# Attention block on one core: two projections moved to steps 6 and 14 of the next image, the last softmax sums checked in place, two tiles of the last stage in halves

## The chip, the cores and the metric

One core of one Trainium2 chip runs the kernel. The metric is the device time of a run in microseconds (us): 196.03 us, the median of three runs (195.88 to 197.74). Engines: PE (TensorE; PEld is its weight load), DVE (VectorE), ACT (ScalarE), POOL (GpSimd) and SP (SyncE, which here only issues DMAs).

## The reference

The input x is 4 images of 256 channels by 32x32 = 1024 positions, in float32. It is group-normalised (32 groups). The first 128 channels of the result go through attention, the other 128 are added to x unchanged:

```
qkv  = w_qkv @ norm[:, :128]                      # 4 heads of 32 channels, N = 1024 positions
attn = softmax(q^T k / sqrt(32), over the keys)
o    = attn @ v                                   # heads side by side: 128 channels
y    = w_proj @ o
y    = (y - mean) * rsqrt(var + 1e-5) * gamma + beta   # mean and var over all 4 images and all positions
out[:, :128] = x[:, :128] + y;   out[:, 128:] = x[:, 128:] + norm[:, 128:]
```

Since `mean` and `var` run over all images, no attention channel of the output can be written before the last projection is done.

## The kernel before

**Tiles and steps.** An image `b` (0 to 3) has two tiles of 512 queries (`n` = 0, 1; tile number `f = 2b + n`), and each tile takes 8 key blocks of 128 keys. That makes 16 steps `g` in an image (tile `n = 0` in steps 0 to 7, `n = 1` in 8 to 15), and 64 steps `s = 16b + g` in all. The softmax is taken without its maximum: exp of the scaled scores, then a division by the sums.

**PE** runs all steps from one list written out by hand (L703 to L723). Iteration `s` holds `scores(s + 1)` (L652: 4 heads, into 4 banks of PSUM), then `weigh(s - 1)` (L668: probabilities times v, accumulated over 8 steps in the one bank `ps_o`), then at most one extra piece of work from the table `extra[s]` (L246 to L264): making v, q or k of the next image, the group means, a projection `project(f)` (L622, key "y"), or `sum_up` (L679, key "sums": sums of the probabilities over the keys, from `acc`). The other seven banks of PSUM form a ring (`turn`, `freed`): every score and every extra takes the next bank, and the first cut of the exponentials is two heads instead of one after a step with an extra.

**ACT** takes, in step order, the exponentials of step `s` (L457, two or three instructions, out of PSUM into a ring of 8 probability tiles), and behind them the copies out of PSUM: `take_o` (L430, the finished tile of `ps_o` to `o_raw`, behind the exponentials of steps 1 and 9), `take_y` (L442, the projected tile; also behind steps 1 and 9), `take_sums` (L437, behind steps 2 and 10). The first `weigh` of a tile overwrites `ps_o`, so it waits for `take_o` of the tile before (L664).

**DVE** adds the probabilities of a tile up into `acc` (L920), makes reciprocals of the sums (`invert`, L925 and L926), multiplies `o_raw` by them (`finish`, L934, in step 15 for `n = 0` and in step 7 of the next image for `n = 1`), and takes the statistics of each projected tile (`y_statistics`, L939).

**SP** turns the sums over (`turn_sums`, L310: `sums` to `sums_c`, 16 columns on each of 128 partitions), stores the reciprocals (L316) and spreads them over the partitions (L322). `finish` waits for that last DMA.

**The order before.** The projection of tile `n = 0` of an image stands in step 0 of the next image, that of `n = 1` in step 8. The last tile's sums are made by PE itself (L686), inverted on DVE (L1001), and multiplied into `o_last` (L1005). Then PE projects tile 6 (L622) and tile 7 (L747), DVE takes the statistics (L1008) and makes the factors `bn` (L1020 to L1032).

**The check of the sums.** Behind all this stands a check that all sums lie between 1e-15 and 1e15; if one does not, the whole attention is made again with maxima. Before, the last tile's sums go through `turn_sums` as well. POOL copies them beside the others (L375), compares (L378, L379) and multiplies (L381) in `in_range`, PE counts (L753), ACT makes the flag `with_max` (L515, L518), and every engine reads the flag and branches (`needs_maxima`, L213). In the runs here the sums are in range.

**The last stage.** ACT applies the factors to eight tiles of 512 columns (L542), DVE adds x (L1065), SP stores (L340).

Of the kernel before, what the change touches and what calls it, by code (L numbers as in the profile page):

```python
# [11 lines left out]
P = 128  # L12
# [8 lines left out]
V_LATER = (10, 11)  # L21
PIECES = 2
# [4 lines left out]
DMA = 16  # L27
# [6 lines left out]
def conv_attention(nc: bass.Bass, x, w_qkv, w_proj, gamma, beta, out):  # L34
# [15 lines left out]
    with ExitStack() as ctx:  # L50
# [39 lines left out]
        sums_all = sb("sums_all", [P, B * NH, SC])  # L90
# [7 lines left out]
        in_range = sb("in_range", [P, 3, B * NH * SC])  # L98
        bad = sb("bad", [1, B * NH * SC + 1])
# [50 lines left out]
        range_parts = sem("range_parts")  # L150
# [9 lines left out]
        range_known = sem("range_known")  # L160
        count_done = sem("count_done")
# [47 lines left out]

        def needs_maxima(eng):  # L210
# [26 lines left out]
        def v_taken(eng, b, n):  # L237
# [3 lines left out]
            else:  # L241
# [10 lines left out]
                 2 * STEPS + 6: ("means", 2, 1, means_taken, 4)}  # L252
        for b in range(B):
            f = b * NH
            if b:
                extra[b * STEPS] = ("y", b - 1, 0, y_ready, f - 1)
                extra[b * STEPS + 1] = ("sums", b - 1, 1, sums_taken, f)
                extra[b * STEPS + MC] = ("y", b - 1, 1, y_ready, f)
            extra[b * STEPS + MC + 1] = ("sums", b, 0, sums_taken, f + 1)
            if b < B - 1:  # L260
                for i, g in enumerate(qk_steps(b)):
                    extra[b * STEPS + g] = ("qk", b + 1, i, qk_by_act, 3 + b * 4 + (i + 1))
                for n, g in enumerate(v_steps(b)):
                    extra[b * STEPS + g] = ("v", b + 1, n, v_by_act, (b + 1) * NH + n)  # L264
# [17 lines left out]
        for what in (("last", 0, 0), ("last", 0, 1), ("y", B - 1, 0), ("y", B - 1, 1), ("count", 0, 0)):  # L282
            turn[what] = len(freed)
            freed.append(None)
# [7 lines left out]
        LAST_SUMS = [home("last", 0, i)[:, 0:BANK // PIECES] for i in range(PIECES)]  # L292

        @block.sync
        def _(sp):
            for q in range(2):
                cols = slice(q * QUARTER, (q + 1) * QUARTER)
                sp.dma_start(x_sb[:, 0, 0, cols], x_d[0, 0][:, cols]).then_inc(x_first[q], DMA)
            sp.dma_start(w_rows[:, 0:3, :], w_qkv.rearrange("(j o) c -> o j c", j=3)).then_inc(w_in, DMA)

            sp.wait_ge(x_first[1], DMA)
            for t in range(T):
                for b in range(B):
                    if t or b:
                        sp.dma_start(x_sb[:, t, b], x_d[b, t]).then_inc(x_in[t][b], DMA)

            def turn_sums(f):

                wait(sp, sums_taken, f + 1)
                sp.dma_start(sums_c[:, f % NH], sums[0:P:D]).then_inc(sums_in, DMA)  # L310

            def store_reciprocals(f):

                wait(sp, rec_done, f + 1)
                wait(sp, rec_in, f * DMA)
                sp.dma_start(rec_d.rearrange("h (i e) -> (h i) e", e=SC), rec_c[:, f % NH]).then_inc(rec_out, DMA)  # L316

            def spread_reciprocals(f):

                wait(sp, rec_out, (f + 1) * DMA)  # L320
                wait(sp, o_ready, f)
                sp.dma_start(rec[:], rec_d.unsqueeze(1).to_broadcast([HEADS, D, BANK])).then_inc(rec_in, DMA)  # L322

            for f in range(B * NH - 1):
                turn_sums(f)
                store_reciprocals(f)
                spread_reciprocals(f)
                if f >= 4:


                    wait(sp, rec_in, (f + 1) * DMA)
                    for b in ((f - 4,) if f < B * NH - 2 else (B - 2, B - 1)):
                        wait(sp, skip_done, b + 1)
                        sp.dma_start(out_d[b, 1], x_sb[:, 1, b]).then_inc(out_sent, DMA)
            turn_sums(B * NH - 1)
            for f in range(B * NH):
                b, n = divmod(f, NH)

                sp.wait_ge(res_ready, f + 1)
                sp.dma_start(out_d[b, 0][:, n * BANK:(n + 1) * BANK], y_sb[:, f, :]).then_inc(out_sent, DMA)  # L340
            sp.wait_ge(out_sent, (B + B * NH) * DMA)

        @block.gpsimd
        def _(pool):
# [29 lines left out]
            pool.wait_ge(sums_in, B * NH * DMA)  # L374
            nc.gpsimd.tensor_copy(sums_all[:, last_f], sums_c[:, last_f % NH]).then_inc(range_parts, 1)  # L375
            pool.wait_ge(range_parts, 1)
            flat = sums_all[:].rearrange("p f e -> p (f e)")
            nc.gpsimd.tensor_scalar(in_range[:, 0], flat, LEAST, None, ALU.is_ge).then_inc(range_parts, 1)  # L378
            nc.gpsimd.tensor_scalar(in_range[:, 1], flat, MOST, None, ALU.is_le).then_inc(range_parts, 1)  # L379
            pool.wait_ge(range_parts, 3)  # L380
            nc.gpsimd.tensor_tensor(in_range[:, 2], in_range[:, 0], in_range[:, 1], ALU.mult).then_inc(range_known, 1)  # L381
# [11 lines left out]
        def _(act):  # L393
# [76 lines left out]
            for b in range(B):  # L470
                f = b * NH
                for g in range(STEPS):
# [11 lines left out]
                    if b == 2 and g == 7:  # L484
                        take_means(2, 1)
                    if b and g == 1:
                        take_o(f - 1)
                        take_y(f - 2)
                    if b and g == 2:
                        take_sums(f - 1)  # L490
                    if g == MC + 1:
                        take_o(f)
                        if b:
                            take_y(f - 1)
                    if g == MC + 2:
                        take_sums(f)
# [13 lines left out]
            take_y(last_f - 1)  # L510
            act.wait_ge(stats_taken, 1)
            nc.scalar.copy(y_sb[:, last_f, :], home("y", B - 1, 1)).then_inc(y_ready, 1)

            act.wait_ge(count_done, 1)
            nc.scalar.activation(bad[:, 0:B * NH * SC], home("count", 0, 0)[0:1, 0:B * NH * SC], ACT.Sign, bias=1.0,  # L515
                                 scale=-1.0 / P, accum_out=bad[:, B * NH * SC:]).then_inc(bad_known, 1)
            act.wait_ge(bad_known, 1)
            nc.scalar.activation(with_max[:], bad[:, B * NH * SC:], ACT.Sign).then_inc(flag_ready, 1)  # L518
# [22 lines left out]
            for f in range(B * NH):  # L541
                nc.scalar.activation(y_sb[:, f, :], y_sb[:, f, :], ACT.Identity, bias=bn[:, 7:8],  # L542
# [3 lines left out]
        def _(pe):  # L546
# [252 lines left out]
        def _(dve):  # L799
# [157 lines left out]
            for b in range(B):  # L957
                f = b * NH
                for g in range(STEPS):
# [28 lines left out]
                    if b == 2 and g == 7:  # L988
# [99 lines left out]
```

## Time and profile before

| what | value |
|---|---|
| median of the runs | 196.03 us |
| the profiled execution: its own time | 196.21 us |
| its span, first to last instruction | 194.5 us |
| busy in the span: PE, DVE, ACT, POOL | 178.1, 167.2, 155.6, 9.0 us |
| mean granted TensorE clock | 0.972 of full speed |

The profiled execution took 1.7 us more than its span, and 0.18 us more than the median. A busy share is a mean over stages with different limits. A matmul in float32 is two instructions in the trace. Start times count from the start of the span. In a row of the timeline the number in brackets is the idle time of the engine just before, with what ended it.

### The profile page before, as it was taken

What the parts mean: (1) busy time and instruction counts of PE and PEld (TensorE: products, weight loads), DVE (VectorE), ACT (ScalarE), POOL (GpSimd) and SP (SyncE); (2) the same over time, 40 slices, a digit from 0 to 9 for tenths busy, and PEclk for the clock granted to TensorE, in tenths of its full rate; (3) what the DMA queues carried; (4) which work ended last, traced back from release to release, by engine and by line L of the source; (5) the groups of instructions that cost most, each with busy time, mean ns of one, the idle gap of its engine ahead of it and who ended that gap; (6) DMA issues with size and microseconds to landing.
All of it is one profiled execution on the core that took longest, in us unless ns stands there. A gap on an engine that the chain in (4) does not pass through costs nothing.

```text
span 194.5 us, 5104 instructions
## 1 busy us (share of the span) xinstructions
PE 178.1 (92%) x2172; PEld 51.6 (27%) x2172; DVE 167.2 (86%) x172; ACT 155.6 (80%) x211; POOL 9.0 (5%) x21
## 2 busy tenths in 40 slices
PE   7999999999999999999999999999899989999200
PEld 7824322223322221242222221241121212132100
DVE  2569999879999999597998986999998979986774
ACT  2158889989899898988898988989988997992383
POOL 4100050000000000000000002000000000000400
PEclk9999999999999999999999999999999999999855
DMA  5891000000100010000100010001300022015037
GB/s 161 302 408 53 0 0 3 0 5 13 50 0 5 0 30 29 0 5 5 54 3 2 3 56 0 6 4 37 127 3 2 7 85 80 2 48 225 3 136 301
DMA packets 7155, 10.95 MB, mean 56 GB/s; under 512 B 2780, under 2 KB 3804, under 8 KB 7132
## 3 DMA queue, kind: packets, MB, share of 16 engines
q1 hardware_dynamic: 6412, 10.28, 14.5%
q10 hardware_dynamic: 720, 0.33, 0.6%
q8 instruction: 18, 0.29, 0.6%
q14 instruction: 5, 0.04, 0.1%
HBM read 6.29 MB, written 4.25 MB: 54 GB/s over the span
## 4 chain that ended last, share of the span: by engine, by line
PE 62%; DVE 18%; DMA 8%; issue 6%; ACT 3%; POOL 1%; ACTq 0%; DVEq 0%; POOLq 0%
PE banks L652 24%; PE banks L668 20%; DVE acc L920 9%; PE banks L587 5%; DMA rec<-rec_d 5%; DVE y_sb L1065 3%; PE banks L558 3%; DMA rec_d<-rec_c 2%; PE banks L612 2%; PE banks L679 2%; PE banks L599 2%; PE banks L622 2%; ACT probs L457 2%; DVE x_sb L894 1%; DVE y_stats L939 1%
## 5 line engine op out<-in xcount | busy, mean ns | idle before, releaser
L457 ACT ACTIVATE probs<-banks 128x1024 f32<-128x1024 f32 (+2 forms) x148 | 125.4, 908 | 18.7 <-PE banks L652 16.7
L920 DVE TENSOR_TENSOR acc<-acc,probs 128x2048 f32<-128x2048 f32 x46 | 105.1, 2284 | 6.3 <-ACT probs L457 5.8
L652 PE MATMUL banks<-qk 32*64 32x512 f32 x1024 | 71.3, 612 | 0.0
L668 PE MATMUL banks<-probs,v_T 128*32 128x512 f32 x512 | 67.8, 604 | 0.0
L652 PEld LDWEIGHTS banks<-qk 32*64 32x64 f32 x1024 | 15.0, 129 | 45.2 <-ACT probs L457 34.9
L668 PEld LDWEIGHTS banks<-probs,v_T 128*32 128x32 f32 x512 | 10.4, 108 | 50.9 <-ACT probs L457 28.4
L920 DVE TENSOR_TENSOR acc<-probs 128x2048 f32<-128x2048 f32 x8 | 18.3, 2282 | 4.2 <-ACT probs L457 4.2
L587 PE MATMUL banks<-xn,w_T 128*32 128x512 f32 x96 | 12.5, 592 | 0.0
L368 POOL TENSOR_TENSOR r<-g_var,half 128x1 f32<-128x1 f32 (+2 forms) x3 | 4.5, 1486 | 113.1 <-DVE g_var L867 113.1
L813 DVE BATCH_NORM_STATS2 stats<-x_sb 128x6 f32<-128x512 f32 x14 | 9.0, 682 | 0.0
L622 PE MATMUL banks<-o_n,w_T 128*32 128x512 f32 x56 | 7.3, 595 | 1.5 <-DVE o_n L934 1.5
L612 PEld LDWEIGHTS banks<-w_T,xn 128*32 128x32 f32 x256 | 7.2, 110 | 5.1 <-issue 4.2
L612 PE MATMUL banks<-w_T,xn 128*32 128x128 f32 x256 | 8.5, 273 | 0.1
L934 DVE TENSOR_TENSOR o_n<-o_raw,rec 128x512 f32<-128x512 f32 x7 | 4.8, 686 | 3.5 <-DMA rec<-rec_d 3.4
L558 PE MATMUL banks<-busy 128*128 128x128 f32 x36 | 6.8, 363 | 1.0 <-POOL busy L345 1.0
L679 PE MATMUL banks<-acc,ones 128*32 128x512 f32 x56 | 7.3, 592 | 0.0
L408 ACT COPY qk<-banks 128x512 f32<-128x512 f32 x12 | 7.2, 597 | 0.0
L1065 DVE TENSOR_TENSOR y_sb<-y_sb,x_sb 128x512 f32<-128x512 f32 x8 | 5.5, 692 | 1.5 <-ACT y_sb L542 1.4
L542 ACT ACTIVATE y_sb<-y_sb,bn 128x512 f32<-128x512 f32 x8 | 5.7, 799 | 1.3 <-DVE bn L1032 1.3
L558 PEld LDWEIGHTS banks<-busy 128*128 128x128 f32 x36 | 6.3, 269 | 1.0 <-POOL busy L345 1.0
L442 ACT COPY y_sb<-banks 128x512 f32<-128x512 f32 x7 | 4.2, 606 | 1.3 <-PE banks L622 1.3
L587 PEld LDWEIGHTS banks<-xn,w_T 128*32 128x32 f32 x96 | 3.1, 110 | 7.2 <-issue 6.9
(83 smaller groups left out, 77.6 us busy)
## 6 DMA issues: line engine op xcount, KB each, us to landing
x_sb<-in_x SPq DMA_DIRECT2D x7, 512.0 KB, 7.3
out<-x_sb SPq DMA_DIRECT2D x4, 512.0 KB, 2.7
out<-y_sb SPq DMA_DIRECT2D x8, 256.0 KB, 2.1
rec<-rec_d SPq DMA_DIRECT2D x7, 256.0 KB
x_sb<-in_x ACTq DMA_DIRECT2D x2, 128.0 KB, 3.2
x_sb<-in_x SPq DMA_DIRECT2D x2, 128.0 KB, 3.0
w_rows<-in_L_conv_w_qkv SPq DMA_DIRECT2D x1, 192.0 KB, 3.2
sums_c<-sums SPq DMA_DIRECT2D x8, 8.0 KB
```

Of the source, the lines that this page charges most:

```text
L408: nc.scalar.copy(qk[:, b % 2, j, n * BANK:(n + 1) * BANK], home("qk", b, i)).then_inc(qk_by_act, 1)
L457: nc.scalar.activation(probs[:, s % RING, h:h + len(at)], banks[:, at[0]:at[-1] + 1], ACT.Exp, scale=SCALE).then_inc(exp_done, 1)
L558: nc.tensor.matmul(banks[:, 0, 0:P], busy[:], busy[:], start=True, stop=True)
L587: made = nc.tensor.matmul(dst[strip], w_T[:, j, strip], xn[:, n * BANK:(n + 1) * BANK], start=True, stop=True)
L612: made = nc.tensor.matmul(dst[strip, i * P:(i + 1) * P], xn[:, keys], w_T[:, 2, :], start=True, stop=True)
L622: made = nc.tensor.matmul(dst[strip], w_T[:, 3, strip], o_n[:], start=True, stop=True)
L652: made = nc.tensor.matmul(banks[wide, into[h]], qk[rows, b % 2, 1, keys], qk[rows, b % 2, 0, n * BANK:(n + 1) * BANK], start=True, stop=True)
L668: made = nc.tensor.matmul(ps_o[rows], v_T[:, b % 2, m, rows], probs[:, s % RING, h], start=(m == 0), stop=(m == MC - 1))
L679: made = nc.tensor.matmul(dst[h * D:(h + 1) * D], ones[:], acc[:, n, h], start=True, stop=True)
L813: made = nc.vector.bn_stats(stats[:, i, n, :], x_sb[:, t, b, n * BANK:(n + 1) * BANK])
L920: nc.vector.tensor_tensor(acc[:, n], old, probs[:, s % RING], ALU.add).then_inc(add_done, 1)
L1065: nc.vector.tensor_tensor(y_sb[:, f, :], y_sb[:, f, :], x_sb[:, 0, b, n * BANK:(n + 1) * BANK], ALU.add)\
```

## The change

- The projections of an image's tiles stand in steps 6 and 14 of the next image (6 and 12 in the last image) instead of steps 0 and 8; `take_y` follows one step later, and so do the statistics of the projected tile. The second group-mean product of the third normalisation moves from step 38 to 39, and what depends on it by one step. In the last image `invert` of its first tile comes one step earlier.
- The last tile's sums no longer go through `turn_sums`. POOL compares the first seven tiles' sums (112 columns) as soon as they are there, and the last tile's sums in place, in two halves of 256 columns, each against both bounds; the product of the two comparisons goes. PE counts both comparisons by accumulating two matmuls: once for the seven tiles, and once for each half of the last. Two of these counts stand ahead of `project(6)`, the third behind it and ahead of the last projection. ACT makes two sign sums and the flag out of them, with the copy of the last projected tile between.
- In the last stage tiles 0 and 7 are done in halves of 256 columns by ACT, DVE and SP.

```diff
+Y_STEPS = (6, 14)
+Y_STEPS_LAST = (6, 12)
...
-                 2 * STEPS + 6: ("means", 2, 1, means_taken, 4)}
+                 2 * STEPS + 7: ("means", 2, 1, means_taken, 4)}
         for b in range(B):
             f = b * NH
             if b:
-                extra[b * STEPS] = ("y", b - 1, 0, y_ready, f - 1)
                 extra[b * STEPS + 1] = ("sums", b - 1, 1, sums_taken, f)
-                extra[b * STEPS + MC] = ("y", b - 1, 1, y_ready, f)
+                extra[b * STEPS + y_steps(b)[0]] = ("y", b - 1, 0, y_ready, f - 1)
+                extra[b * STEPS + y_steps(b)[1]] = ("y", b - 1, 1, y_ready, f)
...
+        HALVES = [slice(i * BANK // 2, (i + 1) * BANK // 2) for i in range(2)]
+        STORES = [(f, cols) for f in range(B * NH) for cols in (HALVES if f in (0, last_f) else [slice(0, BANK)])]
...
# SP
-            turn_sums(B * NH - 1)
-            for f in range(B * NH):
+            for i, (f, cols) in enumerate(STORES):
...
# POOL
             pool.wait_ge(rec_done, last_f)
-            pool.wait_ge(sums_in, B * NH * DMA)
-            nc.gpsimd.tensor_copy(sums_all[:, last_f], sums_c[:, last_f % NH]).then_inc(range_parts, 1)
...
-            nc.gpsimd.tensor_tensor(in_range[:, 2], in_range[:, 0], in_range[:, 1], ALU.mult).then_inc(range_known, 1)
+            nc.gpsimd.tensor_scalar(in_range[:, 0], flat, LEAST, None, ALU.is_ge)
+            nc.gpsimd.tensor_scalar(in_range[:, 1], flat, MOST, None, ALU.is_le).then_inc(range_known, 1)
+            for i, copied in ((1, last_sums_second), (0, sums_taken)):
+                pool.wait_ge(copied, 1 if i else last_f + 1)
+                nc.gpsimd.tensor_scalar(in_range_last[:, i, 0], sums[:, LAST_COLS[i]], LEAST, None, ALU.is_ge)
+                nc.gpsimd.tensor_scalar(in_range_last[:, i, 1], sums[:, LAST_COLS[i]], MOST, None, ALU.is_le)\
+                    .then_inc(range_last, 1)
...
# ACT
                     if b and g == 1:
                         take_o(f - 1)
-                        take_y(f - 2)
+                    if b and g - 1 in y_steps(b):
+                        take_y(f - 2 + y_steps(b).index(g - 1))
...
                     if g == MC + 1:
                         take_o(f)
-                        if b:
-                            take_y(f - 1)
...
             take_y(last_f - 1)
+            act.wait_ge(count_done, 1)
+            nc.scalar.activation(bad[:, 0:EARLY], ..., ACT.Sign, ..., accum_out=bad[:, EARLY:]).then_inc(bad_known, 1)
+            act.wait_ge(count_done, 1 + PIECES)
+            nc.scalar.activation(bad_last[:, 0:BANK], ..., ACT.Sign, ..., accum_out=bad_last[:, BANK:]).then_inc(bad_known, 1)
             act.wait_ge(stats_taken, 1)
             nc.scalar.copy(y_sb[:, last_f, :], home("y", B - 1, 1)).then_inc(y_ready, 1)
...
+            act.wait_ge(bad_known, 2)
+            nc.scalar.activation(with_max[:], bad_last[:, BANK:], ACT.Sign, bias=bad[:, EARLY:]).then_inc(flag_ready, 1)
...
-            for f in range(B * NH):
-                nc.scalar.activation(y_sb[:, f, :], y_sb[:, f, :], ACT.Identity, bias=bn[:, 7:8],
+            for f, cols in STORES:
+                nc.scalar.activation(y_sb[:, f, cols], y_sb[:, f, cols], ACT.Identity, bias=bn[:, 7:8],
                                      scale=bn[:, 6:7]).then_inc(ybn_ready, 1)
...
# PE, behind the last weigh
+            pe.wait_ge(range_known, 1)
+            bank_free("count", 0, 0)
+            for j in range(2):
+                made = nc.tensor.matmul(home("count", 0, 0)[0:1, 0:EARLY], ones[:, 0:1], in_range[:, j],
+                                        start=(j == 0), stop=(j == 1))
+            made.then_inc(count_done, 1)
+            def count_last(i):
+                pe.wait_ge(range_last, 1 if i else PIECES)
+                for j in range(2):
+                    made = nc.tensor.matmul(home("count", 0, 1)[0:1, LAST_COLS[i]], ones[:, 0:1], in_range_last[:, i, j],
+                                            start=(j == 0), stop=(j == 1))
+                made.then_inc(count_done, 1)
+            bank_free("count", 0, 1)
+            count_last(1)
             project(last_f - 1)
+            count_last(0)
             bank_free("y", B - 1, 1)
...
-            pe.wait_ge(range_known, 1)
-            bank_free("count", 0, 0)
-            nc.tensor.matmul(home("count", 0, 0)[0:1, 0:B * NH * SC], ones[:, 0:1], in_range[:, 2], start=True,
-                             stop=True).then_inc(count_done, 1)
...
# DVE
                     if b and g == 3:
-                        y_statistics(f - 2)
                         invert(f - 1)
-                    if b and g == MC + 2:
-                        y_statistics(f - 1)
-                    if g == MC + 3:
+                    if b and g - 1 in y_steps(b):
+                        y_statistics(f - 2 + y_steps(b).index(g - 1))
+                    if g == MC + (2 if b == B - 1 else 3):
                         invert(f)
...
-            for f in range(B * NH):
-                b, n = divmod(f, NH)
-                dve.wait_ge(ybn_ready, f + 1)
-                nc.vector.tensor_tensor(y_sb[:, f, :], y_sb[:, f, :], x_sb[:, 0, b, n * BANK:(n + 1) * BANK], ALU.add)\
+            for i, (f, cols) in enumerate(STORES):
+                dve.wait_ge(ybn_ready, i + 1)
+                nc.vector.tensor_tensor(y_sb[:, f, cols], y_sb[:, f, cols], of_x(f, cols), ALU.add)\
                     .then_inc(res_ready, 1)
```

## Rows read from the trace of the kernel before

**Rows 1.** Page: the chain that ended last, shares of the span

```profile
PE 62%; DVE 18%; DMA 8%; issue 6%; ACT 3%; POOL 1%; ACTq 0%; DVEq 0%; POOLq 0%
```

**Rows 2.** Busy time by stretch: length, then busy us of each engine, clock, DMA

```profile
95.00:117.00 22.00, 22.00 (x258) 5.01 (x242) 19.96 (x19) 19.59 (x27) 0.00 (x0) 1.00 0.05 15
```

**Rows 3.** Timeline (start us, length us, engine, line), image 2 begins, steps 31 to 34

```profile
94.63 1.11 PE L652 MATMUL banks<-qk 32*64 32x512 f32 x16
...
96.67 1.11 PE L652 MATMUL banks<-qk 32*64 32x512 f32 x16
...
99.57 1.11 PE L652 MATMUL banks<-qk 32*64 32x512 f32 x16
99.72 0.59 ACT L430 COPY o_raw<-banks 128x512 f32<-128x512 f32 x1
...
100.61 1.06 PE L668 MATMUL banks<-probs,v_T 128*32 128x512 f32 x8
```

**Rows 4.** Timeline, image 1, second tile begins, steps 25 and 26

```profile
76.35 1.11 PE L652 MATMUL banks<-qk 32*64 32x512 f32 x16
...
79.45 0.60 ACT L430 COPY o_raw<-banks 128x512 f32<-128x512 f32 x1
```

**Rows 5.** Timeline, image 3, where its two tiles begin

```profile
138.28 1.11 PE L652 MATMUL banks<-qk 32*64 32x512 f32 x16
...
140.22 0.68 DVE L934 TENSOR_TENSOR o_n<-o_raw,rec 128x512 f32<-128x512 f32 x1
...
141.04 1.06 PE L622 MATMUL banks<-o_n,w_T 128*32 128x512 f32 x8 [0.66 <-DVE o_n L934]
...
142.04 1.11 PE L652 MATMUL banks<-qk 32*64 32x512 f32 x16
...
157.18 1.11 PE L652 MATMUL banks<-qk 32*64 32x512 f32 x16
...
161.11 1.11 PE L652 MATMUL banks<-qk 32*64 32x512 f32 x16
```

**Rows 6.** Timeline, the last sums to the last stage

```profile
175.38 1.07 PE L686 MATMUL banks<-probs,ones 128*32 128x256 f32 x16
...
177.13 3.36 DVE L1001 RECIPROCAL rec_last<-banks 128x256 f32<-128x256 f32 x2
...
178.84 1.04 PE L622 MATMUL banks<-o_n,w_T 128*32 128x512 f32 x8
...
180.92 1.07 PE L747 MATMUL banks<-o_last,w_T 128*32 128x256 f32 x16 [1.03 <-DVE o_last L1005]
...
181.58 0.54 POOL L378 TENSOR_SCALAR in_range<-sums_all 128x128 f32<-128x128 f32 x1
...
184.72 0.22 DVE L1032 SCALAR_TENSOR_TENSOR bn<-bn,gb 128x1 f32<-128x1 f32 x1
185.48 5.75 ACT L542 ACTIVATE y_sb<-y_sb,bn 128x512 f32<-128x512 f32 x8 [1.26 <-DVE bn L1032]
186.33 5.63 DVE L1065 TENSOR_TENSOR y_sb<-y_sb,x_sb 128x512 f32<-128x512 f32 x8 [1.39 <-ACT y_sb L542]
```

**Rows 7.** The flag's line: queue instructions, ns min/median/max, first and last start

```profile
L213 ACTq TENSOR_LOAD <-with_max x1: 471/471/471, 184.3 to 184.3; - x1
...
L213 DVEq TENSOR_LOAD <-with_max x1: 542/542/542, 184.7 to 184.7; - x1
```

**Rows 8.** DMA issues: xcount, KB each, median us from issue to landing

```profile
out<-y_sb SPq DMA_DIRECT2D x8, 256.0 KB, 2.1
...
rec_d<-rec_c SPq DMA_DIRECT2D x7, 8.0 KB, 1.4
```

**Rows 9.** Timeline of POOL, then of DVE, image 0

```profile
25.36 2.89 POOL L368 TENSOR_TENSOR r<-g_var,half 128x3 f32<-128x3 f32 x1 [17.25 <-DVE g_var L867]
...
25.24 4.62 DVE L920 TENSOR_TENSOR acc<-acc,probs 128x2048 f32<-128x2048 f32 x2
```

**Rows 10.** Timeline of POOL, image 2

```profile
119.78 1.01 POOL L368 TENSOR_TENSOR r<-g_var,half 128x4 f32<-128x4 f32 x1 [91.53 <-DVE g_var L867]
```

More of the change, by code:

```diff
@@ L89, in conv_attention @@
         sums_c = sb("sums_c", [P, NH, SC])
-        sums_all = sb("sums_all", [P, B * NH, SC])
+        sums_all = sb("sums_all", [P, B * NH - 1, SC])
         rec_c = sb("rec_c", [P, NH, SC])
@@ L97, in conv_attention @@
         rec_last = sb("rec_last", [P, BANK])
-        in_range = sb("in_range", [P, 3, B * NH * SC])
-        bad = sb("bad", [1, B * NH * SC + 1])
+        EARLY = (B * NH - 1) * SC
+        in_range = sb("in_range", [P, 2, EARLY])
+        in_range_last = sb("in_range_last", [P, PIECES, 2, BANK // PIECES])
+        bad = sb("bad", [1, EARLY + 1])
+        bad_last = sb("bad_last", [1, BANK + 1])
         with_max = sb("with_max", [1, 1], I32)
@@ L149, in conv_attention @@
         bad_known = sem("bad_known")
-        range_parts = sem("range_parts")
         sums_in = sem("sums_in")
@@ L160, in conv_attention @@
         range_known = sem("range_known")
+        range_last = sem("range_last")
         count_done = sem("count_done")
@@ L208, in v_steps, with y_steps @@
             return V_FIRST if b == 0 else V_LATER
+        def y_steps(b):
+            return Y_STEPS_LAST if b == B - 1 else Y_STEPS
         def needs_maxima(eng):
@@ L281, in conv_attention @@
                 freed.append(what[3:])
-        for what in (("last", 0, 0), ("last", 0, 1), ("y", B - 1, 0), ("y", B - 1, 1), ("count", 0, 0)):
+        for what in (("last", 0, 0), ("last", 0, 1), ("y", B - 1, 0), ("y", B - 1, 1), ("count", 0, 0), ("count", 0, 1)):
             turn[what] = len(freed)
@@ L292, in conv_attention, with of_x @@
         LAST_SUMS = [home("last", 0, i)[:, 0:BANK // PIECES] for i in range(PIECES)]
+        HALVES = [slice(i * BANK // 2, (i + 1) * BANK // 2) for i in range(2)]
+        STORES = [(f, cols) for f in range(B * NH) for cols in (HALVES if f in (0, last_f) else [slice(0, BANK)])]
+        def of_x(f, cols):
+            b, n = divmod(f, NH)
+            return x_sb[:, 0, b, n * BANK + cols.start:n * BANK + cols.stop]
         @block.sync
@@ L334, in _ @@
                         sp.dma_start(out_d[b, 1], x_sb[:, 1, b]).then_inc(out_sent, DMA)
-            turn_sums(B * NH - 1)
-            for f in range(B * NH):
+            for i, (f, cols) in enumerate(STORES):
                 b, n = divmod(f, NH)
-                sp.wait_ge(res_ready, f + 1)
-                sp.dma_start(out_d[b, 0][:, n * BANK:(n + 1) * BANK], y_sb[:, f, :]).then_inc(out_sent, DMA)
-            sp.wait_ge(out_sent, (B + B * NH) * DMA)
+                sp.wait_ge(res_ready, i + 1)
+                sp.dma_start(out_d[b, 0][:, n * BANK + cols.start:n * BANK + cols.stop], y_sb[:, f, cols])\
+                    .then_inc(out_sent, DMA)
+            sp.wait_ge(out_sent, (B + len(STORES)) * DMA)
         @block.gpsimd
@@ L483, in _ @@
                         take_means(2, 0)
-                    if b == 2 and g == 7:
+                    if b == 2 and g == 8:
                         take_means(2, 1)
@@ L510, in _ @@
             take_y(last_f - 1)
+            act.wait_ge(count_done, 1)
+            nc.scalar.activation(bad[:, 0:EARLY], home("count", 0, 0)[0:1, 0:EARLY], ACT.Sign, bias=1.0,
+                                 scale=-0.5 / P, accum_out=bad[:, EARLY:]).then_inc(bad_known, 1)
+            act.wait_ge(count_done, 1 + PIECES)
+            nc.scalar.activation(bad_last[:, 0:BANK], home("count", 0, 1)[0:1, 0:BANK], ACT.Sign, bias=1.0,
+                                 scale=-0.5 / P, accum_out=bad_last[:, BANK:]).then_inc(bad_known, 1)
             act.wait_ge(stats_taken, 1)
             nc.scalar.copy(y_sb[:, last_f, :], home("y", B - 1, 1)).then_inc(y_ready, 1)
[L514 to L518, printed above, removed]
+            act.wait_ge(bad_known, 2)
+            nc.scalar.activation(with_max[:], bad_last[:, BANK:], ACT.Sign, bias=bad[:, EARLY:]).then_inc(flag_ready, 1)
             with act.If(needs_maxima(act)):
@@ L987, in _ @@
                         group_deviations(2)
-                    if b == 2 and g == 7:
+                    if b == 2 and g == 8:
                         group_variances(2)
```

4 lines of the change are left out of this document (removed).

## The prediction

> **What bounds the kernel now.** I read the chain of waits first: 62% of the span lies on PE [rows 1]. Its length alone does not say where PE is short of time, so next came the busy times by stretch: from 95 to 117 us PE is busy for all 22.00 us, with DVE and ACT each idle for some 2 us [rows 2]. There everything that PE does counts in full, and every new gap in it is lost. Then the timeline, at the places from which projections go. In images 1 and 2 PE passes them without a gap: a step takes 96.67 - 94.63 = 2.04 us, a step with a projection 99.57 - 96.67 = 2.90, so a projection costs 0.86 [rows 3]. Only in image 3 does PE wait for `o_n`: the same two steps take 142.04 - 138.28 = 3.76 and 161.11 - 157.18 = 3.93 [rows 5], 0.86 and 1.03 more than undisturbed. Last the end: DVE's reciprocals, PE's last projection, statistics, factors, flag, last stage [rows 6].
>
> **Projections out of steps 0 and 8.** *What goes:* the two waits of image 3, 0.86 + 1.03 = 1.89 us. In images 1 and 2 nothing goes, since the projections are only moved and PE still has all of them to do.
>
> *What comes:* the projection was the cover of another wait. The first `weigh` of a tile waits for the copy `o_raw`, which ACT makes behind the exponentials of the same step. In image 2 that copy ends 99.72 + 0.59 = 100.31, which is 3.64 us after the start of that step's scores at 96.67; `weigh` starts at 100.61, only 0.30 later [rows 3]. Without the projection, PE stands before that `weigh` after one step and one set of scores: 2.04 + (100.61 - 99.57) = 3.08 us after 96.67. From the end of a copy on another engine to the start of a matmul I take 141.04 - 140.90 = 0.14 [rows 5]. So PE waits 3.64 + 0.14 - 3.08 = **0.70 us**. At the second tile of image 1 the copy ends 79.45 + 0.60 - 76.35 = 3.70 after the scores start [rows 4]: 0.76. That step's exponentials are three instructions; by the plan of the PSUM ring after the change, all three images have three there and two or three in the first tile. There are six such places (steps 1 and 9 of images 1 to 3), and no other extra lies in step 0 or 8. Together 3 x 0.70 + 3 x 0.76 = 4.38 us. Each could lie between 0.56 (no handover) and 0.90 (the longest copy, plus the handover as long again); the value is nearest to the rows themselves.
>
> `take_y` leaves ACT's steps 1 and 9 along with it, but it stands behind `take_o` there and so does not bring the copy forward. The next statistics on DVE move with it, and `finish` of steps 7 and 15 now stands close behind the projection that frees `o_n`; DVE has idle time there, and its sums are needed later than it gives them. Some three exponentials fewer on ACT cost and give nothing, as ACT is not what PE waits for elsewhere. Net on PE: 4.38 - 1.89 = **+2.49 us** by the last sums.
>
> **Counts ahead of the last projection.** PE now counts 2 x 112 + 4 x 256 = 1248 columns before the last projection. A projection moves 512 columns in 0.86 us, side by side in four strips, so a column costs 1.68 ns and the counts 2.10 us. The cover: before, PE was done with projection 6 at 178.84 + 0.86 = 179.70 and the last one began at 180.92 [rows 6], 1.22 us later, held by the reciprocals. The reciprocals started at 177.13 behind `finish`, and come earlier relative to PE now, so they are not what is late next; the statistics L1008 are. Net 2.10 - 1.22 = **+0.88 us**.
>
> The waits added in front of the counts: no trace shows a comparison of 256 columns. 128 columns took 0.54 [rows 6]; twice as many take between 0.54 and 1.07. In the old clock: last sums 175.38 + 1.07 = 176.45, ACT's copy at most 0.60 [rows 4], two comparisons until 178.1 to 179.2; PE comes at 178.84 + 0.37 = 179.2. The second pair ends at 179.2 to 181.4, PE comes at 180.9. So between nothing and 0.5 us; I take nothing, since fixed cost makes the larger comparison less than double. Behind the waiting count stands the last projection, and behind that the whole end.
>
> **The flag.** Before, it was the flag that ACT waited for: bn was ready at 184.72 + 0.22 = 184.94 and ACT began at 185.48 [rows 6], 1.2 us after its load of the flag at 184.3 [rows 7]. Now the flag comes about a copy after the last statistics and is no longer late by much. But DVE reads the flag too, behind its own factors: its load starts at 184.7 and takes 0.54 against ACT's 0.47 [rows 7], so with ACT's 1.2 DVE cannot begin the last stage before about 186.0 to 186.1; it began at 186.33. Gain 0.25 us (from nothing to 0.8, if only ACT's first half tile of about 0.5 counted).
>
> **Halves.** DVE's eight adds took 5.63 us [rows 6], 0.70 each; six of these and four halves at an estimated 0.37 make about 5.71: +0.08. The first half saves nothing beyond the 0.25, as DVE's branch ends last. The last store falls from 256 KB (2.1 us to landing) towards 8 KB (1.4) [rows 8]: between nothing and 0.7; I take 0.2, as half the bytes are nearer to the first row.
>
> **The sum:** +2.49 + 0.88 - 0.25 + 0.08 - 0.20 = +3.0 us on the profiled execution's 196.21, so 199.2. The median shown is 0.18 lower, so I forecast **199.0**.
>
> **POOL beside DVE.** A power of 3 columns took 2.89 us while DVE added [rows 9], one of 4 columns 1.01 where DVE was mostly idle [rows 10]: POOL can be held for some 1.9 us. The two adds beside it took 4.62 together, no more than 2.31 each [rows 9], so DVE lost nothing. The Trainium skill, "SBUF — State Buffer", section "Who interferes with whom", has the two share a port that the instruction that starts first keeps whole, when DVE has two inputs in SBUF and POOL reads there. By that rule the comparisons of the first seven tiles could also hold up the adds of the last tile, where POOL starts first, while the last tile's comparisons would be free, as the reciprocals beside them read PSUM.
>
> **Rivals.** *No new wait* (0.16): ACT gives `o_raw` in time. For it: PE never waited there before. Against: the distance 3.64 is a chain of scores, exponentials and copy, in order on ACT. With a wait of w at each of the six places the whole is 6w - 1.89 + 0.88 - 0.37 = 6w - 1.38; it turns at w = 0.23. At w = 0 it gives 196.03 - 1.38 = 194.6, or up to 195.6 if DVE's adds, which end last in part of image 3, give back 1 us. *POOL too late for PE* (0.06): a held comparison makes the count, and the last projection behind it, 1.9 us later, less 0.3 of slack: 200.6. Against: in that stretch DVE works on PSUM. *Early comparisons against the adds* (0.06): two of up to 0.54 on DVE's way to the last sums: 200.1. Against: rows 9. It is the one that the port rule above would bring. *My forecast* (0.72): six waits near 0.7, the counts in front of the last projection.
>
> **The numbers.** 1% is about what a measurement of this kernel can tell from no change: faster is under 194.07, slower over 197.99. The six waits at 0.56 and the cheaper ends of store and branch give 196.03 + 3.36 - 1.38 - 1.05 = 197.0, their upper ends with the comparisons' 0.5 give 196.03 + 5.4 - 1.38 + 0.45 + 0.5 = 201.0; both ends at once are unlikely. The range 197.4 to 200.4 leaves out the first rival, the far ends, and part of the second: about 2 in 10. Slower: 0.63 of the forecast and 0.12 of the two middle rivals, 0.75. The same: 0.09 of the forecast and 0.10 of the first rival, 0.19. Faster: 0.06, where the first rival meets the cheap ends.
>
> **What would show it.** Right: in the timeline `weigh` of steps 16, 24, 32, 40, 48 and 56 starts 0.1 to 0.2 us after `o_raw` ends, with an idle PE of 0.5 to 0.8 ahead of it, and no wait for `o_n`; the last projection follows the third count without a gap; the third L686 starts some 2.5 us later than 175.38, L1008 some 3.4 later than before; the first add of the last stage comes 1.1 to 1.2 us after bn. Wrong: `weigh` starts well after `o_raw`; PE idle ahead of the last projection; a clock below full in the images.

## The result, and the profile after

The changed kernel takes 199.89 us in the median of its runs (199.02 to 200.91, 4 runs), the kernel before, run beside it, 196.18: a ratio of 1.0162, 95% interval [1.0106, 1.0218]. The change makes the kernel slower.

The profiled execution of after took 199.02 us, with a span of 197.2 against 194.5. The clock granted to TensorE is no part of it: 0.977 of full speed after, 0.972 before. Spans are compared from the first group of scores on in everything that follows, because the start-up varies between profiled executions, whatever the kernel (the last section). Before, the first scores start at 11.27, so 183.23 us of the span lie behind them; after, they start at 11.17, and 186.03 lie behind. **The loss is 2.80 us**, and it falls in two places. A time "from the first scores" has this start taken off.

The timeline of PE and of ACT after, at the first `weigh` of a tile (start, us, engine, line, operation, out<-in, shapes; in brackets the idle time just before and what ended it):

```profile
54.78 1.11 PE L672 MATMUL banks<-qk 32*64 32x512 f32 x16
...
56.82 1.11 PE L672 MATMUL banks<-qk 32*64 32x512 f32 x16
...
57.82 0.59 ACT L448 COPY o_raw<-banks 128x512 f32<-128x512 f32 x1
58.51 1.06 PE L688 MATMUL banks<-probs,v_T 128*32 128x512 f32 x8 [0.58 <-issue]
...
79.94 0.59 ACT L448 COPY o_raw<-banks 128x512 f32<-128x512 f32 x1
80.59 1.06 PE L688 MATMUL banks<-probs,v_T 128*32 128x512 f32 x8 [0.54 <-ACT o_raw L448]
...
159.43 1.11 PE L672 MATMUL banks<-qk 32*64 32x512 f32 x16
...
161.47 1.11 PE L672 MATMUL banks<-qk 32*64 32x512 f32 x16
162.52 0.61 ACT L448 COPY o_raw<-banks 128x512 f32<-128x512 f32 x1
163.18 1.06 PE L688 MATMUL banks<-probs,v_T 128*32 128x512 f32 x8 [0.60 <-ACT o_raw L448]
```

Undisturbed, `weigh` starts 1.04 us after the scores in front of it. Here it starts 58.51 - 56.82 = 1.69 after them, 0.65 late, and 0.10 after the copy `o_raw` ends. All six places (first and second tile of images 1 to 3) show it, each 0.05 to 0.11 after its copy. They are late by 0.65, 0.61, 0.65, 0.66, 0.66 and 0.67, together 3.90. What [rows 5] showed before, PE waiting for `o_n` ahead of a projection, is gone: no projection has idle time in front of it. Net, the third group of last sums (the "third sums" below) starts 177.27 - 11.17 = 166.10 from the first scores instead of 175.38 - 11.27 = 164.11 [rows 6]: **+1.99**.

The second place is the tail. The same view, from the last sums on:

```profile
177.27 1.07 PE L706 MATMUL banks<-probs,ones 128*32 128x256 f32 x16
...
177.98 3.37 DVE L1034 RECIPROCAL rec_last<-banks 128x256 f32<-128x256 f32 x2 [1.54 <-PE banks L706]
...
180.55 0.85 POOL L397 TENSOR_SCALAR in_range_last<-sums 128x256 f32<-128x256 f32 x1
...
180.73 0.55 PE L766 MATMUL banks<-in_range,ones 128*1 128x112 f32 x4
...
182.84 0.81 PE L774 MATMUL banks<-in_range_last,ones 128*1 128x256 f32 x3
...
183.28 0.42 PE L786 MATMUL banks<-o_last,w_T 128*32 128x256 f32 x3
...
183.52 1.21 PE L786 MATMUL banks<-o_last,w_T 128*32 128x256 f32 x13
...
184.82 0.70 DVE L1041 BATCH_NORM_STATS2 y_stats<-banks 128x6 f32<-128x512 f32 x1 [0.36 <-PE banks L786]
...
187.50 0.22 DVE L1065 SCALAR_TENSOR_TENSOR bn<-bn,gb 128x1 f32<-128x1 f32 x1
187.75 6.31 ACT L562 ACTIVATE y_sb<-y_sb,bn 128x256 f32<-128x256 f32 x10 [1.43 <-DVE bn L1065]
188.62 0.76 DVE L1097 TENSOR_TENSOR y_sb<-y_sb,x_sb 128x256 f32<-128x256 f32 x2 [0.91 <-ACT y_sb L562]
...
189.58 4.93 DVE L1097 TENSOR_TENSOR y_sb<-y_sb,x_sb 128x512 f32<-128x512 f32 x8 [0.20 <-ACT y_sb L562]
```

Before, PE waited 1.03 us for `o_last` ahead of the last projection [rows 6]. After, it begins at 183.28, beside the last matmuls of the third count (so its row is split in two), and no idle time stands in front of it: the counts fill the place, and more. The last statistics start 7.55 us behind the third sums instead of 182.05 - 175.38 = 6.67: **+0.88**. The first addition follows `bn` after 188.62 - 187.72 = 0.90 instead of 186.33 - 184.94 = 1.39: -0.49. The additions with their waits last 5.89 instead of 5.63: +0.26. From the last addition to the end of the span it is 2.69 instead of 2.54: +0.15. Sum: 1.99 + 0.88 - 0.49 + 0.26 + 0.15 = 2.79, of 2.80 (spans are read to 0.1).

On the page, the shares of the chain that ended last tell the same in one line; PE was 62% of it before [rows 1]:

```profile
PE 83%; DVE 5%; ACT 4%; issue 3%; DMA 2%; POOL 1%; ACTq 0%; SPq 0%; DVEq 0%
```

DVE's additions of `probs` and the two DMAs of the reciprocals, which were 9%, 5% and 2% of the chain before, are no longer among its named parts. PE is 83% of it, so a wait or a matmul added there counts.

### The profile page after: what moved, and what is told of

It is laid out like the page before. It is cut to its first block, busy times and chain, and to the rows that moved or that the text cites. A ratio compares the mean times of both kernels' runs of the same rounds, so it can differ in the third digit from the quotient of the medians.

```text
span 197.2 us, 5130 instructions
## 1 busy us (share of the span) xinstructions
PE 178.7 (91%) x2182; PEld 52.5 (27%) x2182; DVE 168.0 (85%) x174; ACT 156.4 (79%) x212; POOL 13.5 (7%) x23
## 4 chain that ended last, share of the span: by engine, by line
PE 83%; DVE 5%; ACT 4%; issue 3%; DMA 2%; POOL 1%; ACTq 0%; SPq 0%; DVEq 0%
PE banks L672 32%; PE banks L688 30%; PE banks L607 5%; PE banks L642 3%; PE banks L632 3%; PE banks L699 3%; ACT probs L475 3%; DVE y_sb L1097 2%; PE banks L619 2%; DMA x_sb<-in_x 2%; PE banks L706 2%; ACT o_raw L448 1%; PE banks L594 1%; PE banks L774 1%; ACT y_sb L562 1%
## 5 line engine op out<-in xcount | busy, mean ns | idle before, releaser
L562 ACT ACTIVATE y_sb<-y_sb,bn 128x512 f32<-128x512 f32 (+1 forms) x10 | 6.3, 714 | 1.4 <-DVE bn L1065 1.4
L578 PE MATMUL banks<-busy 128*128 128x128 f32 x36 | 6.1, 333 | 1.0 <-POOL busy L362 1.0
L1097 DVE TENSOR_TENSOR y_sb<-y_sb,x_sb 128x512 f32<-128x512 f32 (+1 forms) x10 | 5.6, 584 | 1.2 <-ACT y_sb L562 1.1
L973 DVE BATCH_NORM_STATS2 y_stats<-y_sb 128x6 f32<-128x512 f32 x7 | 4.8, 688 | 1.8 <-ACT y_sb L460 1.8
L578 PEld LDWEIGHTS banks<-busy 128*128 128x128 f32 x36 | 5.6, 244 | 1.0 <-POOL busy L362 1.0
```

Of the source, the lines that this page charges most:

```text
L562: nc.scalar.activation(y_sb[:, f, cols], y_sb[:, f, cols], ACT.Identity, bias=bn[:, 7:8], scale=bn[:, 6:7]).then_inc(ybn_ready, 1)
L578: nc.tensor.matmul(banks[:, 0, 0:P], busy[:], busy[:], start=True, stop=True)
L1097: nc.vector.tensor_tensor(y_sb[:, f, cols], y_sb[:, f, cols], of_x(f, cols), ALU.add)\
```

## The experiments

Each table row is one kernel's profiled execution, and its median with the ratio to the kernel before run beside it. "Third sums" and "first addition" are counted from the first scores.

| kernel | third sums | first addition | rest of the span from the first scores | median, us (runs) | ratio, 95% interval |
|---|---|---|---|---|---|
| before | 164.11 | 175.06 | 183.23 | | |
| after | 166.10 | 177.45 | 186.03 | 199.89 (4) | 1.0162 [1.0106, 1.0218] |
| e1, moves only | 166.10 | 175.74 | 183.89 | 196.76 (10) | 1.0051 [1.0018, 1.0084] |
| e2, tail only | 163.87 | 175.23 | 183.84 | 196.76 (10) | 1.0048 [1.0011, 1.0085] |
| e3, more matmuls in the gap | 166.10 | 177.46 | 186.07 | 200.36 (4) | 1.0232 [1.0175, 1.0289] |
| e4, early copy | 163.62 | 174.97 | 183.53 | 196.47 (10) | 1.0037 [1.0013, 1.0061] |
| e5, moves in the last image only | 163.87 | 175.23 | 183.78 | 196.87 (10) | 1.0032 [0.9992, 1.0073] |
| e6, counts behind | 166.11 | 176.50 | 185.45 | 198.20 (4) | 1.0110 [1.0035, 1.0185] |
| e7, whole tiles | 166.11 | 177.46 | 185.61 | 198.69 (4) | 1.0134 [1.0065, 1.0203] |
| e8, combined | 163.20 | 173.80 | 181.93 | 195.57 (10) | 0.9969 [0.9931, 1.0006] |
| e9, e8 again | 163.20 | 173.80 | 181.98 | 194.84 (12) | 0.9947 [0.9913, 0.9980] |

**e1, the moved projections alone.** Everything else is as before.

```diff
-                extra[b * STEPS] = ("y", b - 1, 0, y_ready, f - 1)
-                extra[b * STEPS + MC] = ("y", b - 1, 1, y_ready, f)
+                extra[b * STEPS + y_steps(b)[0]] = ("y", b - 1, 0, y_ready, f - 1)
+                extra[b * STEPS + y_steps(b)[1]] = ("y", b - 1, 1, y_ready, f)
```

> The kernel before with the moved projections alone (steps 6 and 14, 6 and 12 in the last image); the check of the sums and the last stage are as before. My theory: six waits of 0.61 to 0.67 us for o_raw come, 1.89 us of waits for o_n go, so the third L686 group starts 1.9 us later than 175.38. Behind it part of that is given back, because the reciprocals no longer wait for o_n: they start at 178.0 instead of 177.13. Sum +0.9 us: span 195.4, time 196.9 to 197.1. Rival (the moves carry the whole loss, the tail costs nothing): span 197.2, time 199.0. Rival (the moves cost nothing): span 194.5.

**e2, the tail alone.** The projections stay in steps 0 and 8, with their copies and statistics.

```diff
-Y_STEPS = (6, 14)
-Y_STEPS_LAST = (6, 12)
+Y_STEPS = (0, 8)
+Y_STEPS_LAST = (0, 8)
```

> The changed kernel with the projections back in steps 0 and 8, everything that goes with them as before; the check in place, the counts and the halves stay. My theory: no wait for o_raw, two for o_n; the third L686 group starts at 175.4; the counts push the last projection from 180.9 to about 181.6, bn from 184.94 to 185.8, and the last stage is as long as in the changed kernel: span 195.3, time 196.9 to 197.2. Rival (the moves carry the whole loss): span 194.5 or less, time 196.0. Rival (the tail carries it): span 197, time 199.

Measured, from the first scores: e1 +0.66, e2 +0.61 against before. Together that is 1.27, and the whole change costs 2.80. The two do not add up, and the tail of e1 shows why:

```profile
178.02 3.37 DVE L1005 RECIPROCAL rec_last<-banks 128x256 f32<-128x256 f32 x2 [1.54 <-PE banks L691]
...
180.77 1.04 PE L627 MATMUL banks<-o_n,w_T 128*32 128x512 f32 x8
...
181.81 1.07 PE L752 MATMUL banks<-o_last,w_T 128*32 128x256 f32 x16
```

The third sums of e1 come 1.99 later than before, exactly as in after. But the reciprocals come only 178.02 - 11.21 - (177.13 - 11.27) = 0.95 later, since before they stood behind `finish`, which waited for a DMA. PE's idle time between projection 6 (ending 180.77 + 0.86 = 181.63) and the last one (181.81) has shrunk from 1.22 to 0.18. So the stall of [rows 6] took up 1.04 of the loss, of which 0.82 reaches the last statistics (e1 needs 5.85 from the third sums to them, before 6.67): they start at 183.16 behind those of tile 6, which keep DVE busy from 182.55 on. In e2 the counts take up that same stall: 7.55, +0.88, the figure of after. The 1.22 us cover either part, but only once. And in e1 as in e2 the flag is no longer what ends last: the first addition follows `bn` 0.49 and 0.48 sooner than before, a gain that after has once too. Shared stall 0.82, shared gain 0.49, and 0.24 by which the third sums of e2 come earlier than before, make 1.55 where 1.27 and 2.80 lie 1.53 apart.

The 0.24 lies in one wait, that for `o_n` at the second tile of image 3 (before, then e2):

```profile
160.12 1.06 PE L622 MATMUL banks<-o_n,w_T 128*32 128x512 f32 x8 [0.83 <-DVE o_n L934]
```

```profile
161.37 1.07 PE L643 MATMUL banks<-o_n,w_T 128*32 128x512 f32 x8 [0.59 <-DVE o_n L969]
```

In both, DVE stands idle for this `o_n` until the DMA of the spread reciprocals has landed (1.15 us before, 0.92 in e2), and in e2 it starts 0.24 sooner. So a wait for `o_n` can differ by some 0.2 between executions of the same order of steps, and the 1.89 taken away is known no better than that.

e2 bears on a rival too. Its early comparisons on POOL lie beside DVE's additions of `probs`:

```profile
170.97 4.56 DVE L955 TENSOR_TENSOR acc<-acc,probs 128x2048 f32<-128x2048 f32 x2
171.14 2.41 POOL L392 TENSOR_SCALAR in_range<-sums_all 128x112 f32<-128x112 f32 x1 [48.87 <-DVE rec_c L961]
```

The comparison of 112 columns, which took 0.50 us in after where DVE had just been idle, takes 2.41 here, while DVE's two additions last 4.56 together, 2.28 each, as everywhere. In after POOL started first, 0.24 us ahead of an addition:

```profile
168.06 0.50 POOL L392 TENSOR_SCALAR in_range<-sums_all 128x112 f32<-128x112 f32 x1 [45.30 <-DVE rec_c L960]
...
168.30 2.29 DVE L954 TENSOR_TENSOR acc<-acc,probs 128x2048 f32<-128x2048 f32 x1 [0.33 <-ACT probs L475]
...
168.53 2.41 POOL L393 TENSOR_SCALAR in_range<-sums_all 128x112 f32<-128x112 f32 x1
```

Even there the addition lasts 2.29. The Trainium skill, "SBUF — State Buffer", section "Who interferes with whom", gives the shared port to the instruction that starts first. The second comparison, behind a running addition, agrees; the first one, which should have held the addition for up to 0.26 us, held nothing that the trace shows.

**e3, more work in the gap.** If PE really stands still for the copy, matmuls put there are free. In the steps with the wait, ahead of the real scores, PE makes four more of 256 columns into the same banks, which the real ones overwrite.

```diff
+                if b and g in (2, MC + 2):
+                    for h in range(HEADS):
+                        ...
+                        nc.tensor.matmul(banks[0:P // 2, into[h], 0:BANK // 2], qk[rows, b % 2, 1, m * P:m * P + P // 2],
+                                         qk[rows, b % 2, 0, n * BANK:n * BANK + BANK // 2], start=True, stop=True)
```

> The changed kernel with more work for PE and no more of anything else: in steps 2 and 10 of images 1 to 3 the scores of the first 64 keys and the first 256 columns are made twice, 0.43 us of matmul in each of six places, between the weigh of the step before and the first weigh of the tile. My theory: PE stands 0.6 us idle there, waiting for the copy o_raw, so the extra work is free: weigh starts at the same distance from the scores before, the idle time falls to 0.2, time 198.8 to 199.4. Rival (PE has no slack, the loss is work and not a wait): 6 x 0.43 = 2.6 us more, time 201.6.

```profile
103.03 1.06 PE L693 MATMUL banks<-probs,v_T 128*32 128x512 f32 x8 [0.18 <-issue]
...
164.65 1.06 PE L693 MATMUL banks<-probs,v_T 128*32 128x512 f32 x8 [0.20 <-ACT o_raw L448]
```

The idle time ahead of `weigh` falls from 0.58 and 0.60 to 0.18 and 0.20, and from the first scores the span grows by 0.04 for 6 x 0.43 = 2.58 us of added matmuls. They are free: PE waits for something else there. The median, 200.36, says no more, as its interval overlaps that of after and the profiled execution began its scores 1.46 us later.

**e4, the awaited copy earlier.** ACT makes `take_o` inside the exponentials of steps 1 and 9, after two of the four heads, instead of behind them.

```diff
+            early = {1, 2} if o_inside(s) else set()
+            cuts = sorted({0, first, HEADS} | early | {h for h in range(1, HEADS) if (at + h) % BANKS == 0})
...
+                    if h == 2 and o_inside(s):
+                        take_o(s // MC - 1)
```

> The changed kernel with the copy o_raw brought forward on ACT in images 1 to 3: in steps 1 and 9 it stands between the exponentials of the second and the third head instead of behind all four (cuts after the first and second head there). PE's order is that of the changed kernel. My theory: the copy ends some 0.7 to 0.8 us earlier, so the six waits of PE, 3.9 us, all but go; of this DVE's adds give back about 1 us in the last image, so the third L686 group starts at 173.4 to 174.6 instead of 177.27; span 193.3 to 194.7, time 195.0 to 196.5. Rival (ACT's later exponentials hold the next scores as long): no gain, time 199.0.

```profile
56.71 1.11 PE L680 MATMUL banks<-qk 32*64 32x512 f32 x16
...
56.87 0.60 ACT L454 COPY o_raw<-banks 128x512 f32<-128x512 f32 x1
...
57.76 1.07 PE L696 MATMUL banks<-probs,v_T 128*32 128x512 f32 x8
...
142.99 1.07 PE L707 MATMUL banks<-acc,ones 128*32 128x512 f32 x8 [0.51 <-DVE acc L962]
```

Now the copy ends at 57.47, `weigh` starts 1.05 after the scores, and of the six waits 0.19 is left at one place. The gain over after is 2.50 us, and not 3.90: 0.51 and 0.23 of idle time appear at `sum_up` in the last image, where PE waits for DVE's `acc`. Counted from scores to scores, these two steps take 143.99 - 140.11 = 3.88 and 162.46 - 159.13 = 3.33 instead of 2.90, and the 0.98 + 0.43 = 1.41 is what is missing; about 1 was expected. So the copy is the cause of the six waits, and DVE's additions are the next bound in the last image.

**e5, the moves in the last image alone.** Images 1 and 2 keep steps 0 and 8, so four of the six waits should go.

```diff
-Y_STEPS = (6, 14)
+Y_STEPS = (0, 8)
```

(`take_y` stands behind `take_o`, as before.)

> The changed kernel with the projections moved in the last image alone (6 and 12); in images 1 and 2 they stand in steps 0 and 8, where they cover the copy o_raw. Spans are given from the first group of scores (before 183.2, changed 186.0 us), since the stage ahead of it differs from run to run by up to 1.6 us whatever the kernel. My theory: four of the six waits go, 0.61 to 0.66 us each, 2.55 us in all; two of 0.66 stay in the last image: 183.5 us, time 196.2 to 196.8. Rival (PE has slack in images 1 and 2 and the waits cost only in the last image): 186.0, time 199.

Two waits stay, both in the last image (0.58 and 0.60 of idle time), with 0.17 for `acc`. The gain over after is 2.25, 0.3 short of the 2.55 expected. The missing part lies in the first of the two steps: from scores to scores it takes 144.25 - 140.33 = 3.92, where it takes 3.55 in after. The waits go with the places, less what DVE takes back.

**e6, the counts of the last tile behind the last projection**, with ACT's copy of the last tile ahead of the sign sums.

```diff
-            count_last(1)
-            count_last(0)
             ... (the last projection)
+            bank_free("count", 0, 1)
+            count_last(1)
+            count_last(0)
```

> The changed kernel with the counts of the last tile's sums behind the last projection (the count of the first seven tiles stays ahead of projection 6), and ACT's copy of the last projected tile ahead of its sign sums. My theory: the last projection starts 1.5 us earlier, bn with it; now the flag ends last: two counts, one sign sum, the flag and 1.25 us of branch put ACT's first instruction of the last stage some 0.8 us earlier than in the changed kernel. From the first scores 185.2 us, time 198.2. Rival (the reciprocals or POOL hold the last projection, the counts are covered): 186.0, time 199.

```profile
181.70 1.19 PE L783 MATMUL banks<-o_last,w_T 128*32 128x256 f32 x16
...
182.73 1.89 PE L774 MATMUL banks<-in_range_last,ones 128*1 128x256 f32 x8
...
185.37 0.29 ACT L538 ACTIVATE with_max<-bad_last,bad 1x1 int32<-1x1 f32 x1
...
186.92 6.31 ACT L562 ACTIVATE y_sb<-y_sb,bn 128x256 f32<-128x256 f32 x10 [1.26 <-DVE bn L1066]
```

The last projection starts 1.46 earlier than in after (183.28 - 11.17 against 181.70 - 11.05), but the first addition only 0.95 earlier: the flag, at 185.37 + 0.29 = 185.66, is again what ACT waits for. ACT begins 1.26 behind it, as before the change, where the flag was ready at 184.22 and ACT began at 185.48 [rows 6]. From the first scores the whole comes 0.58 earlier: the halves begin sooner behind ACT (187.55 - 186.92 = 0.63, in after 0.87), but then wait for it, so that the additions last 6.14 instead of 5.89.

**e7, whole tiles in the last stage.**

```diff
-        STORES = [(f, cols) for f in range(B * NH) for cols in (HALVES if f in (0, last_f) else [slice(0, BANK)])]
+        STORES = [(f, cols) for f in range(B * NH) for cols in [slice(0, BANK)]]
```

> The changed kernel with the last stage in eight whole tiles. My theory: the halves give nothing at the start, because DVE's own branch lets it begin 0.9 us after bn in any case, and lose a little after it, since the first whole tile behind two halves leaves ACT later: whole tiles from bn to the end 9.1 us instead of 9.5, so 185.6 us from the first scores, 0.4 less than the changed kernel. Rival (the halves bring what they look like, half a tile at each end, 0.3 to 0.6 us): 186.4.

```profile
187.68 5.76 ACT L562 ACTIVATE y_sb<-y_sb,bn 128x512 f32<-128x512 f32 x8 [1.44 <-DVE bn L1065]
...
188.55 5.61 DVE L1097 TENSOR_TENSOR y_sb<-y_sb,x_sb 128x512 f32<-128x512 f32 x8 [0.91 <-ACT y_sb L562]
```

The first addition comes at 188.55 - 11.09 = 177.46, in after at 177.45: the first half saves nothing. The halves cost 186.03 - 185.61 = 0.42: 0.28 in the additions (5.89 against 5.61; a half takes 0.42 where a whole tile takes 0.69, and the first whole one waits 0.20 for ACT) and the rest behind the last addition. The ratios' intervals of e7 and after overlap; the difference rests on the profiles.

**e8, what helped, together:** moves in the last image alone (e5), the early copy only there (e4), counts behind (e6), whole tiles (e7).

```diff
-Y_STEPS = (6, 14)
+Y_STEPS = (0, 8)
...
+            return bool(b == B - 1) and g in (1, MC + 1)
...
(and the edits of e4, e6 and e7)
```

> What the runs so far point to: projections in steps 0 and 8 in images 1 and 2, in 6 and 12 in the last image with o_raw copied inside the exponentials there; the last tile's counts behind the last projection; whole tiles. My theory: against the kernel before the waits for o_n, 1.9 us, go and waits for DVE's adds of about 0.9 come, and the flag needs no DMA, which puts ACT's first instruction of the last stage about 1 us earlier: 182.3 us from the first scores against 183.2, time 0.5% under the kernel before. Rival (DVE's adds and the flag give all of it back): 183.2, no difference.

```profile
143.20 1.07 PE L707 MATMUL banks<-acc,ones 128*32 128x512 f32 x8 [0.51 <-DVE acc L963]
...
179.01 1.19 PE L791 MATMUL banks<-o_last,w_T 128*32 128x256 f32 x16
...
184.22 5.75 ACT L570 ACTIVATE y_sb<-y_sb,bn 128x512 f32<-128x512 f32 x8 [1.25 <-DVE bn L1074]
...
185.07 5.63 DVE L1106 TENSOR_TENSOR y_sb<-y_sb,x_sb 128x512 f32<-128x512 f32 x8 [1.48 <-ACT y_sb L570]
```

The third sums come 0.91 earlier than before, the first addition 1.26 earlier, the end 1.30 earlier. The 0.91 comes from one of the two places in image 3. In its first tile the step takes 144.20 - 140.27 = 3.93 from scores to scores, 1.03 more than undisturbed, half of it the wait for `acc` shown; e5, without the early copy, has 3.92 there, and before it cost 0.86. There the move loses 0.17 and the early copy gives nothing. In the second tile the step takes 162.24 - 159.34 = 2.90, with no wait, where e5 takes 3.57 and before lost 1.03. The median was 0.9969 of before, with an interval that just held 1, so it ran once more:

> The same kernel as e8_combo once more, for its interval. If the gain of 1.30 us from the first scores on is real, the ratio to the kernel before is again below 1, about 0.993 to 0.997 (194.7 to 195.5 against 196.0), and the first addition comes again within 0.3 us of 185.07 - 11.27 = 173.80 us behind the first scores. If that gain was chance, the ratio lies at 1.000 and the first addition at 175.0 or later behind the first scores, as in the kernel before.

The ratio is 0.9947 [0.9913, 0.9980], with the third sums at 163.20 and the first addition at 173.80 from the first scores, as in e8. The move pays where it takes a wait for `o_n` away and no other wait follows, in the second tile of the last image, once the copy it lays bare is brought forward. With the changes of the tail the gain is small, about half a per cent. Moving that one projection alone was not run.

## Why the prediction was right, and where its sizes were off

The time lies in the range, and the direction and the mechanism of the loss held: six new waits and the counts, less the waits for `o_n`. Several terms were mis-sized, and that their sum comes within 0.2 is in part luck: errors of +0.50 and +0.24 on one side and -0.18 and -0.35 on the other cancel. Term by term, in us:

| term | forecast | measured |
|---|---|---|
| six waits for `o_raw` | +4.38 | +3.90 |
| waits for `o_n` in image 3 | -1.89 | gone, -1.89 |
| third sums, net of these two | +2.49 | +1.99 |
| counts less the cover of 1.22 | +0.88 | +0.88 |
| flag and first addition | -0.25 | -0.49 |
| halves | +0.08 | +0.26 |
| behind the last addition | -0.20 | +0.15 |
| sum | +3.00 | +2.79 |

- **The projection was the cover of another wait: shown.** e3 (work there is free), e4 (the wait goes with the copy) and e5 (it goes with the place) show it in three ways. The mis-sized part is the handover. The distance from the scores of the step before to the end of the copy was forecast as 3.64 for the first tiles and 3.70 for the second; it is 58.41 - 54.78 = 3.63 (the copy starts at 57.82 and takes 0.59) and 163.13 - 159.43 = 3.70. From there to `weigh` I took 0.14, from a multiplication on DVE to a projection [rows 5]; from this copy it is 0.10 and 0.05. Over six places that is 0.4 to 0.5 too much.
- **The counts: right in size, and for the reason given**, the stall of 1.22 as their cover (e1, e2). Nothing was lost at the comparisons either: POOL took 0.85 for 256 columns, inside the 0.54 to 1.07 of the forecast, and PE does not idle for them. The margin is small: the fourth comparison ends at 181.37 + 0.85 = 182.22, and PE loads its weights for the third count at 182.41, under the running projection. The rival *POOL too late for PE* is out.
- **The flag: the step that failed is the 1.2 us** which I carried over from ACT to DVE's branch. DVE loads the flag at 187.5 and adds at 188.62, so about 1.1, and the first addition comes 0.90 behind `bn`, not 1.1 to 1.2. That ACT's half tile does not shorten it was right (e7).
- **The halves: the step that failed is "an estimated 0.37"** for half an addition, which took 0.42, and a wait of 0.20 for ACT, which the sum did not have.
- **The last store: a wrong sign.** I let half the bytes be worth 0.2. In after a store of 128 KB takes about as long to land as one of 256 KB, 2.0 us against 2.1:

```profile
out<-y_sb SPq DMA_DIRECT2D x6, 256.0 KB, 2.1
...
out<-y_sb SPq DMA_DIRECT2D x4, 128.0 KB, 2.0
```

- **The other rivals.** *No new wait* is out: w is 0.65, well over the 0.23 at which it turns. *Early comparisons against the adds* is out in after and in e2, above; POOL was the one held.
- **Median and profiled time.** I took the median as 0.18 below the profiled time, as it stood for before. After, it is 0.87 above: its four runs lie at 199.0 and 199.1 and at 200.7 and 200.9. So the median's 199.89 lies 0.9 above the forecast although the sum of the terms is 0.2 too high: where the median of four such runs falls is chance, and the prediction has no term for it. The step between the two levels, 1.7 to 1.9, is about that of the start-up below. In e2 the profiled execution, with the late start, is one of three of the ten at 198.2 to 198.4, the others lying at 196.2 to 197.3. No trace of a run at the upper level of after exists, so that the two are the same is not shown.

What stays open: why the DMA of the spread reciprocals landed 0.24 sooner in e2 than before.

## What to carry to other kernels

Before a piece of work is moved out of a step, look at what its engine would wait for in its absence: here the projection hid a PSUM copy that was 3.6 us in coming, and moving it away cost six waits of 0.65 us for two of 0.9 taken away. Ask the same again once that wait is gone: in one of the six places DVE's additions then held PE just as long. An idle stretch on the path pays for one edit only: two parts that cost 0.66 and 0.61 us alone cost 2.80 together, since each alone was paid for by the same stall of 1.22 us and the same late flag. A move that fails as a whole can still pay in one place, so its cost and gain are read place by place.

## What the runs showed that was not expected

The start-up has two lengths. In the profiled executions of before, after, e1, e4 and e5 to e9 the first scores start at 11.05 to 11.32 us, in e2 and e3 at 12.76 and 12.63. The difference is in PE's own speed over the first matmuls, with the same instructions (after, then e2):

```profile
6.28 0.69 PE L578 MATMUL banks<-busy 128*128 128x128 f32 x4
```

```profile
6.59 1.20 PE L579 MATMUL banks<-busy 128*128 128x128 f32 x4
```

Four matmuls take 0.69 us in one and 1.20 in the other, while the granted clock from 6 to 9 us reads 1.00 of full speed in both. What decides it is not shown. Over the whole start-up it is worth 1.3 to 1.7 us, more than most edits here, which is why spans are compared from the first scores.
